# A gated recurrent layer on one core: who prepares tables, centred weights and low halves in the opening

## The edit

The change touches the opening, that is what comes ahead of the loop and step 0 of it, and the buffers that it shares with the loop.

- `tokens_by_time`, 13 small copies that turn the cosine, sine, count and causal tables together with PE, goes from VectorE to ScalarE, right behind `exp_k(0, 0)`. Its DMAs go ahead of the first context tile and have a semaphore of their own. `fold` stays on VectorE, and moves ahead.
- `centre` is cut in two. The mean (`mean`) stays on VectorE, the subtraction goes to GpSimd in four pieces per unit, behind all router products. Router products have three buffers instead of two.
- The low halves of units o0 and o1 go from VectorE to GpSimd (`lo_half`). For these, ScalarE's `split_unit` first scales the f32 stage in place and then writes the high half from it.
- `scale_of` loses two operations: the guard goes into `spread`, the factor 2^14 into `ones` (1/2^14) and the constants.
- On ScalarE, step 0 has its splits in another order, and unit 7's is at the end of the step. On VectorE, `lo_unit(3)` goes into step 0. PE waits for units o0 and o1 in step 1, not 0.
- `sg`, `o_sb`, `g_split` and `squares` change places in `work`, and with them a wait on `s_up` goes and one on `s_ss` comes.

The diff, cut to its core:

```diff
-        sg = work[:, 0:C]
-        o_sb = work[:, C:2 * C]
+        o_sb = work[:, 0:C]
...
-        g_split = work[:, 6 * C:7 * C].bitcast(F16)
+        g_split = work[:, C:2 * C].bitcast(F16)
...
-        squares = work[:, 6 * C:7 * C]
+        sg = work[:, 6 * C:7 * C]
         tmp = work[:, 7 * C:8 * C]
+        squares = tmp
...
-        routed = (x_ring[:, 3, :], tmp)
+        routed = (x_ring[:, 3, :], tmp, v)
...
@@ PE: step, and the code ahead of the loop
                     if opening(i):
                         for r in range(5, 9):
                             bound_row(r)
-                        pe.wait_ge(s_rw, 8)
+                        pe.wait_ge(s_rw, 7)
                         route_products(i)
...
                         for g in range(2):
-                            unit_ready(i, UO + g)
                             values_ready(i, g)
                             values(i, g)
                 if prev:
                     for g in range(2):
+                        unit_ready(p, UO + g)
...
-            for n in range(3):
-                bound_row(n)
+            bound_row(0)
             rows_by_time(turn[:, P:P + 2 * DK + 1], 2 * DK + 1, 1)
             rows_by_time(causal_m[:, :], P, 3)
...
-            pe.wait_ge(s_tc, 8)
+            pe.wait_ge(s_tc, 7)
+            for n in range(1, 3):
+                bound_row(n)
...
@@ ACT: tokens_by_time is new here (13 copies), called between exp_k(0, 0) and bound_unit(0)
-                for part in (slice(0, UW // 2), slice(UW // 2, UW)):
-                    A(hi_of(u)[:, part], stage_of(u)[:, part], ACT.Copy, scale=sw[:, u:u + 1]).then_inc(s_whi, 1)
+                for h, part in enumerate((slice(0, UW // 2), slice(UW // 2, UW))):
+                    if u < UO:
+                        A(hi_of(u)[:, part], stage_of(u)[:, part], ACT.Copy, scale=sw[:, u:u + 1]).then_inc(s_whi, 1)
+                    else:
+                        A(stage_of(u)[:, part], stage_of(u)[:, part], ACT.Copy, scale=sw[:, u:u + 1]).then_inc(s_wst, 1)
+                        act.wait_ge(s_wst, 2 * (u - UO) + h + 1)
+                        A(hi_of(u)[:, part], stage_of(u)[:, part], ACT.Copy).then_inc(s_whi, 1)
...
@@ ACT: step
                 if main:
+                    copy_v(i, 0)
+                    act.wait_ge(s_qtp, i + 1)
+                    A(q_sb, ps_t[0][:, :], ACT.Copy).then_inc(s_qt, 1)
                     if opening(i):
                         split_unit(4)
-                    copy_v(i, 0)
-                    if opening(i):
-                        split_unit(5)
-                    act.wait_ge(s_qtp, i + 1)
-                    A(q_sb, ps_t[0][:, :], ACT.Copy).then_inc(s_qt, 1)
                     copy_v(i, 1)
-                    if opening(i):
-                        split_unit(6)
                     act.wait_ge(s_ktp, i + 1)
                     A(k_sb, ps_t[1][:, :], ACT.Copy).then_inc(s_kt, 1)
+                if opening(i):
+                    split_unit(5)
+                    silu_gate(i, 0)
+                    split_unit(6)
                 if nxt:
                     polynomial(n)
-                if main:
-                    if opening(i):
-                        split_unit(7)
-                        wait_lo(act, UO + 1)
+                if main and not opening(i):
                     silu_gate(i, 0)
...
                 if nxt2:
                     exp_k(i + 2, (slot + 2) % 4)
+                if opening(i):
+                    split_unit(7)
...
@@ DVE: scale_of, mean (of centre), step, and the order ahead of the loop
-                V.tensor_scalar(diag[n % 2], ident[:, :], mx[:, u:u + 1], None, ALU.mult).then_inc(s_diag, 1)
+                V.tensor_scalar(diag[n % 2], ident[:, :], mx[:, u:u + 1], TINY, ALU.mult, ALU.max).then_inc(s_diag, 1)
...
-                V.tensor_scalar(mx[:, u:u + 1], mx[:, u:u + 1], TINY, None, ALU.max).then_inc(s_sm, 1)
-                dve.wait_ge(s_sm, 3 * count - 2)
                 V.reciprocal(sw[:, u:u + 1], mx[:, u:u + 1]).then_inc(s_sm, 1)
-                dve.wait_ge(s_sm, 3 * count - 1)
-                V.tensor_scalar(sw[:, u:u + 1], sw[:, u:u + 1], top, None, ALU.mult).then_inc(s_sm, 1)
...
                 after(dve, s_wcentred, m)
-                V.tensor_reduce(w_mean, rows, AX_X, ALU.add).then_inc(s_wmean, 1)
...
-                V.tensor_tensor(rows, rows, w_mean.rearrange("p (r o) -> p r o", o=1).to_broadcast([P, KC * H // 2, DV]),
-                                ALU.subtract).then_inc(s_wcentred, 1)
+                V.tensor_reduce(w_mean, stage_of(u).rearrange("p (r d) -> p r d", d=DV), AX_X, ALU.add).then_inc(s_wmean, 1)
+                dve.wait_ge(s_wmean, m + 1)
+                V.tensor_scalar(w_mean, w_mean, 1.0 / DV, None, ALU.mult).then_inc(s_mean_sub, 1)
...
                     denominator_scan(n)
+                if main and opening(i):
+                    lo_unit(3)
...
+                    after(dve, s_ss, i)
                     rotate(dve, V, i, 0, q_sb, rot_q, s_r1q, s_rq)
...
                 if main:
-                    if opening(i):
-                        lo_unit(6)
                     same(i)
...
-                if main and opening(i):
-                    lo_unit(7)
...
-            tokens_by_time()
...
             h_low(0)
+            mean(UV)
             lo_unit(1)
             set_scale(2)
             set_scale(3)
-            route_chunk(2)
-            route_chunk(3)
-            centre(UV)
-            for m in range(4, 8):
+            for m in range(2, 8):
                 route_chunk(m)
+            mean(UV + 1)
             split_route_weights()
-            centre(UV + 1)
...
-            lo_unit(3)
...
@@ POOL: new functions, step, and the order ahead of the loop
+            def centre(u):
+                m = u - UV
+                pool.wait_ge(s_mean_sub, m + 1)
+                pool.wait_ge(s_wsum, u + 1)
+                pool.wait_ge(s_wprod, 4 * (m + 1))
+                for c in range(4):
+                    rows = stage_of(u)[:, c * C:(c + 1) * C].rearrange("p (r d) -> p r d", d=DV)
+                    last = G.tensor_tensor(rows, rows, per_head(w_mean, c * H, (c + 1) * H, DV), ALU.subtract)
+                last.then_inc(s_wcentred, 1)
+
+            def lo_half(u, h):
+                part = slice(h * UW // 2, (h + 1) * UW // 2)
+                pool.wait_ge(s_whi, 2 * u + h + 1)
+                pool.wait_ge(s_wlo, 2 * u + h)
+                G.tensor_tensor(lo_of(u)[:, part], stage_of(u)[:, part], hi_of(u)[:, part], ALU.subtract).then_inc(s_wlo, 1)
...
+                if opening(i):
+                    lo_half(UO, 0)
                 if nxt:
                     second_scale(n)
+                if opening(i):
+                    lo_half(UO, 1)
                 if nxt2:
                     first_scale(i + 2)
                     exp_kv(i + 2)
+                if opening(i):
+                    lo_half(UO + 1, 0)
+                    lo_half(UO + 1, 1)
...
             router_products(1)
-            pool.wait_ge(s_tc, 8)
+            centre(UV)
+            centre(UV + 1)
+            pool.wait_ge(s_fold, 1)
```

More of the change, by code:

```diff
@@ L205, in flamingo_layer @@
             ("max_done", "wsum_done", "bound_diag", "bound_row", "wbound_all", "wscale_done", "whi_done", "wlo_done"))
+        s_tables = sem("tables_loaded")
         s_router, s_base = sem("router_loaded"), sem("base_done")
@@ L228, in flamingo_layer @@
         s_dlp, s_dlc, s_dl = sem("logits_matmul"), sem("logits_copied"), sem("route_logits")
+        s_hsc, s_fold, s_mean_sub = sem("h_scale"), sem("fold_done"), sem("mean_ready")
+        s_wst = sem("stage_scaled")
         s_rw, s_rws = sem("route_weights"), sem("route_weights_scaled")
@@ L341, in _ @@
                 sp.dma_start(dst, src).then_inc(s_const, 16)
+            for dst, src in ((causal_m[:, :], causal), (cos2[:, :], cos_rows), (sin2[:, :], sin_rows),
+                             (cnt_c[:, :], count_rows)):
+                sp.dma_start(dst, src).then_inc(s_tables, 16)
             load_v(0)
@@ L344, in _ @@
             load_unit(1)
+            for dst, src in ((x_ring[:, 2, :], router[0:1, :].to_broadcast([P, C])),
+                             (x_ring[:, 3, :], router[1:2, :].to_broadcast([P, C]))):
+                sp.dma_start(dst, src).then_inc(s_router, 16)
             sp.wait_ge(s_x, 16)
             load_x(1, 1)
[L347 to L351, removed]
             for u in range(2, 8):
@@ L595, in _, with tokens_by_time @@
             A(sgn[:, 0:KC], cw1, ACT.Abs).then_inc(s_ca, 1)
+            def tokens_by_time():
+                act.wait_ge(s_tables, 16 * 4)
+                A(turn[:, P:P + DK], cos2[:, :], ACT.Copy).then_inc(s_tcc, 1)
+                A(turn[:, P + DK:P + 2 * DK], sin2[:, :], ACT.Copy).then_inc(s_tcc, 1)
+                act.wait_ge(s_tcc, 2)
+                A(turn[:, P + 2 * DK:P + 2 * DK + 1], cnt_c[:, :], ACT.Copy).then_inc(s_tc, 1)
+                act.wait_ge(s_tp, 1)
```

(66 more changed lines are left out.)

## What the kernel has to compute

```python
x = x + tanh(g_xattn) * wkv(time_decay, time_first, layernorm(x), ctx)   # a recurrence over the 512 steps
h = layernorm(x)                                   # (batch and length change places: attention runs over the 8)
h = silu(h_prev * conv_w[:, 0] + h * conv_w[:, 1])
q, k, v, g = silu(h @ Wq), h @ Wk, h @ Wv, h @ Wg  # Wq, Wk 1024x512; Wv, Wg 1024x1024
q, k = rotary(q), rotary(k)                        # 16 heads, 32 dims of q and k, 64 of v
scores = softmax(einsum('bhld,hdr->bhlr', v, router_w))   # 2 routes
onehot = one_hot(argmax(scores))
norm = 1 / cumsum(onehot)
qk = (q * scores * onehot * norm) @ (k * onehot)^T * 32 ** -0.5, lower triangle
o = qk @ v
o = (o - mean(o)) / sqrt(var(o) + 1e-5)            # per head
x = x + tanh(g_ffn) * ((silu(g) * o) @ Wout)       # Wout 1024x1024
```

## The kernel as it stood

| what | value |
|---|---|
| time, median of 3 runs | 1722.92 us (1722.74 to 1723.07) |
| the profiled execution | 1723.12 us, span in the trace 1721.3 us |
| PE busy | 1584.1 us, 92% of the span |
| DVE busy | 1457.5 us, 85% |
| ACT busy | 754.0 us, 44% |
| POOL busy | 661.9 us, 38% |
| chain that ended last, by engine | PE 87%, DVE 8%, issue 2%, ACT 1%, POOL 1% |
| PE busy in 0 to 180 us / DVE busy in 0 to 180 us | 60.0 us / 151.9 us |
| PE busy in 180 to 200, 200 to 220, 220 to 260, 260 to 310 us | 20.00, 19.75, 40.00, 50.00 us |

### Its profile

One profiled execution on the slowest core, in us unless ns is written; L12 is line 12 of the kernel. 1 busy time (PEld: TensorE's weight loads), 2 busy tenths in 40 slices (PEclk: granted clock), 3 DMA queues, 4 the chain that ended last, 5 costly groups with the idle time before them and its releaser, 6 DMA issues.

```text
span 1721.3 us, 37826 instructions
## 1 busy us (share of the span) xinstructions
PE 1584.1 (92%) x15863; PEld 824.3 (48%) x15863; DVE 1457.5 (85%) x2014; ACT 754.0 (44%) x965; POOL 661.9 (38%) x716
## 2 busy tenths in 40 slices
PE   0425999999999999999999999999999999999996
PEld 0112455555555555555555555555555555555552
DVE  7889888888898888888998888888988888889832
ACT  4825444444434444444444444444344444444420
POOL 1421344433344444333344444333444443333421
PEclk9957999999999999999999999999999999999998
DMA  9500011110010111111101111100101111101000
GB/s 270 198 13 1 26 38 38 38 38 26 26 36 28 37 38 38 38 30 29 32 27 37 38 38 38 38 26 26 37 26 38 38 38 38 35 26 30 14 14 25
DMA packets 23417, 70.78 MB, mean 41 GB/s; under 512 B 2256, under 2 KB 2512, under 8 KB 23248
## 3 DMA queue, kind: packets, MB, share of 16 engines
q1 hardware_dynamic: 23248, 68.37, 13.7%
HBM read 51.59 MB, written 16.78 MB: 40 GB/s over the span
## 4 chain that ended last, share of the span: by engine, by line
PE 87%; DVE 8%; issue 2%; ACT 1%; POOL 1%; DMA 0%; SPq 0%; POOLq 0%; DVEq 0%; ACTq 0%
PE ps_g L388 25%; PE ps_g L389 25%; PE ps_g L392 25%; PE ps_o L549 4%; PE ps_t L380 3%; PE ps_o L380 2%; DVE big L795 2%; PE ps_t L534 1%; DVE seg L867 1%; PE ps_s L534 1%; PE ps_t L486 1%; DVE big L836 1%; PE ps_s L511 0%; DVE seg L858 0%; ACT big L612 0%
## 5 line engine op out<-in xcount | busy, mean ns | idle before, releaser
L388 PE MATMUL ps_g<-big,h_hi 128*128 128x512 f16 x1536 | 586.1, 382 | 6.2 <-DVE h_lo L1037 5.9
L389 PE MATMUL ps_g<-big,h_hi 128*128 128x512 f16 x1536 | 585.4, 381 | 0.0
L392 PE MATMUL ps_g<-big,h_lo 128*128 128x512 f16 x1536 | 585.1, 381 | 0.0
L392 PEld LDWEIGHTS ps_g<-big,h_lo 128*128 128x128 f16 x1536 | 150.9, 98 | 183.5 <-issue 3.9
L388 PEld LDWEIGHTS ps_g<-big,h_hi 128*128 128x128 f16 x1536 | 153.6, 100 | 174.4 <-issue 10.8
L389 PEld LDWEIGHTS ps_g<-big,h_hi 128*128 128x128 f16 x1536 | 150.9, 98 | 165.2 <-issue 3.5
L1193 POOL TENSOR_TENSOR small<-small 128x1 f32<-128x1 f32 x64 | 14.3, 223 | 560.9 <-DVE small L852 560.8
L388 PE MATMUL ps_g<-big 128*128 128x512 f16 x512 | 195.1, 381 | 0.7 <-DVE big L926 0.7
L389 PE MATMUL ps_g<-big 128*128 128x512 f16 x512 | 194.5, 380 | 0.0
L392 PE MATMUL ps_g<-big 128*128 128x512 f16 x512 | 194.4, 380 | 0.0
L1212 POOL TENSOR_TENSOR vx<-vx,ek 128x1024 f32<-128x1024 f32 x32 | 75.4, 2355 | 288.2 <-ACT ek L621 278.3
(11 more groups left out here) (173 smaller groups left out, 2853.9 us busy)
## 6 DMA issues: line engine op xcount, KB each, us to landing
x_ring<-in_x SPq DMA_DIRECT2D x32, 512.0 KB
vx<-in_ctx SPq DMA_DIRECT2D x32, 512.0 KB
out<-x_ring SPq DMA_DIRECT2D x32, 512.0 KB
big<-in_wv SPq DMA_DIRECT2D x2, 2048.0 KB, 21.2
big<-in_wg SPq DMA_DIRECT2D x2, 2048.0 KB, 20.8
big<-in_wout SPq DMA_DIRECT2D x2, 2048.0 KB, 20.1
big<-in_wq SPq DMA_DIRECT2D x1, 2048.0 KB, 14.4
big<-in_wk SPq DMA_DIRECT2D x1, 2048.0 KB, 19.7
```

The source lines that it names most:

```text
L388: nc.tensor.matmul(dst[:, :], hi, hi_of(u)[:, kc * HALF:(kc + 1) * HALF], start=(kc == 0), stop=False)
L389: nc.tensor.matmul(dst[:, :], hi, lo_of(u)[:, kc * HALF:(kc + 1) * HALF], start=False, stop=False)
L392: last = nc.tensor.matmul(dst[:, :], lo, hi_of(u)[:, kc * HALF:(kc + 1) * HALF], start=False, stop=(kc == KC - 1))
```

## On the chip

| | before | after |
|---|---|---|
| median | 1722.99 us | 1738.73 us |
| lowest to highest | 1722.74 to 1723.80 us | 1737.37 to 1739.03 us |
| span of the profiled execution | 1721.3 us | 1736.8 us |

The account below looks back on a forecast made before the run. VectorE sets the pace until the matrix engine becomes gapless near 180 us; of 27 us saved about 5 remain ahead of h, but step 1's coefficients come 5 us later: 1723 + 5 = 1728, predicted as 1727 us, 1713 to 1737.

Parts of the forecast that it names:

- the opening alone decides: Matrix engine works almost without a gap from loop step 1, near 180 us; before that VectorE sets the pace.
- the 27 us taken off VectorE: Work leaving VectorE: table copies 5.4 us, two centrings 8.9, two pairs of low halves 9.6, guard operations about 3.
- the 10 us put on the exclusion: Eight centring pieces and the low halves on GpSimd still hold VectorE up, some 10 us.
- the 8 us put on the wait for the centring: Second mean waits for the first centring, behind all router products on GpSimd: 8 us of idle VectorE.
- the one on h: Step 0: recurrence's output gains next to nothing, only unit 7's low half, 4.8 us, is saved; h 3 us earlier.
- 5 us later than before: Step 1's signs and coefficients, which the matrix engine needs, come 5 us later than in the kernel before.
- 5 us at this point: Ahead of the next h: 27 - 10 - 8 - 4 leaves about 5 us of gain.
- its 1728 us: Kernel time from step 1's later signs and coefficients: 1723 + 5 = 1728 us; the stated prediction is 1727.
- o1's split, 7.8 us, ahead of step 1's squares: Unit 7's split on ScalarE, 7.8 us, precedes step 1's squares, which begin near 185 us; VectorE waits for them.
- GpSimd's two low halves of o1: On GpSimd two low halves, about 9 us, still stand ahead of the head factors.
- the four passes instead of two: On ScalarE an output unit's split becomes four passes instead of two, 7.8 us instead of 3.9.

## Afterwards

### Why the prediction was right in its direction and wrong in its size

The change moved work from VectorE to ScalarE and GpSimd while the weights are prepared. The forecast was 1727 us, 1713 to 1737; measured were 1738.73 us against 1722.99 before, beyond the upper end.

**The cause.** The loss comes from where step 0's new work stands, in ScalarE's program above all. The split of unit o0 (ScalarE's scaling of its weights and writing of its high half) was put behind the silu of the gate's first half, and that silu waited 13.8 us for PE's gate projection, whose first matmuls started at 148.9 us, behind VectorE's coefficients of step 0. The recurrence's polynomial stands behind both, so VectorE idled 13.3 us for it. Then the split of unit o1, 7.8 us, stood ahead of ScalarE's squares of step 1 (for the norm of each head), and VectorE idled 10.7 us for those before it went on to the signs and coefficients of the routes, which PE needs for the attention. With o0's split ahead of the gate's silu alone the kernel took 1733.70 us. With o1's split besides in two halves in ScalarE's idle times, and GpSimd's low halves ordered to match, it took 1723.73 us: 5.0 + 10.0 = 15.0 of the 15.7 us, with not one operation less. How the 10.0 us divide between ScalarE's order and GpSimd's was not measured. With all of step 0 put back, and the rest of the change kept, it took 1722.64 us.

**What held.** PE works almost without a gap from 220 us on in the kernel after (399.58 of 400 us busy from 400 to 800), so the opening alone decides; the forecast said so. It also said that of the 27 us taken off VectorE little would reach the end, since VectorE and GpSimd exclude each other and the second mean waits for the first centring. Both are in the trace. Against the 10 us put on the exclusion stand 8.8 ahead of the loop: two low halves on VectorE took 7.95 us instead of 4.80 while GpSimd multiplied, and small operations took 6.9 us instead of 1.3 while it centred. Against the 8 us put on the wait for the centring stand 6.3, with 4.3 more for router products. With the part ahead of the loop alone the kernel took 1722.64 us, so it gained next to nothing. The Trainium skill, SBUF — State Buffer, in the section on who interferes with whom, states that a port pair of the on-chip memory shared by the two engines is an exclusive lock, held for a whole instruction, and that a VectorE instruction with two inputs from that memory contends with GpSimd's reads, as does a copy or scaling in one of its two-port modes, while a reduction never does. The trace agrees: VectorE's 128x1024 router reductions took 1.21 to 1.22 us each beside GpSimd's products, and a mere 64-column copy took 3.90 us beside a GpSimd low half in the run with o1's low halves in step 1.

**The step that failed** is the one on h: the forecast said that o0's split "stands ahead of the polynomial, so the recurrence's output gains next to nothing", and that with the saved low halves h comes 3 us earlier. The split was priced by its own four passes. But what ended last ahead of it was the gate projection, and the output started 9.2 us later (157.80 to 167.03). The 4.8 us of o1's low halves saved behind it made up half of that, and h came 4.5 us later. That is 7.5 of the 9.4 us by which step 1's last coefficients came later than the forecast had them (5 us later than before, against 14.4). The forecast's own sum also left 5 us at this point where it went on with 3, and its 1728 us became 1727, both without a reason given.

**What the forecast had of the second half.** It put o1's split, 7.8 us, ahead of step 1's squares with nothing to hide it, and this held: the squares started 12.2 us later than before, 4.5 of them from h and 7.7 from the split. That the kernel got slower, as forecast, was therefore not luck. It also named GpSimd's two low halves of o1 in that place, but added nothing for them; beside the second of them VectorE's copy of 64 columns behind the squares took 2.48 us instead of 0.37, and from the squares to the last coefficients 2.3 us more passed than before. That makes up the 14.4 us of the coefficients: 4.5 + 7.7 + 2.3, but for rounding. Nor did the forecast have a term for what PE does behind a long wait. PE waited 9.0 us for the signs, began with them 14.6 us later than before (210.80 against 196.24 us), and ran its first matmuls behind them at 0.63 us instead of 0.38, which is worth some 1.3 us: 15.9 in all, against the 15.7 us measured.

**The passes.** The forecast gave the four passes instead of two as a reason of its own. With two passes and the order of the change the kernel took 1735.04 us, so they are worth 3.7 of the 15.7 us in that place. In ScalarE's idle times the four cost nothing that could be measured (1723.73 us, and 1723.47 for the kernel before beside it).

**What stays open.** The single shares depend on order: the wait for GpSimd's low halves is worth some 2.3 us on the chain of the kernel after, and 8.6 us once the splits are out of the way and the low halves stand in step 1 (1730.90 us with them, 1722.34 us without). The kernel with the splits in idle time is no faster than before, although its coefficients come 1.3 us earlier: there PE reached the signs at 197.25 us (196.24 before) without waiting, since it had started step 1 only at 178.76 (178.32 before), behind the low halves of h, which took 3.39 us instead of 1.42 beside GpSimd. Whether an order that keeps GpSimd away from h would make the kernel faster than before wasn't tried.

### What to carry to other kernels

When work moves to an idle engine, find its new place in that engine's program and ask what the instruction ahead of it waits for: here the recurrence's output came 9.2 us later with a split of 7.8 us behind a silu that waited 13.8 us for another engine, and 6.5 us of that came back with the split in front of the silu. Behind it, ask who waits for the next instruction: an engine that is busy 44% of the time can still set the pace for the few operations that others need at once. Work moved from VectorE to GpSimd came free here only where VectorE was reducing (1.21 to 1.22 us each beside GpSimd's products), adding from PSUM (0.67 us each for 128x512 beside a product, 0.68 without one), or waiting in the meantime; some 17 us taken off it ahead of the loop gained nothing that can be measured (1722.64 us with that part of the change alone, 1723.2 us before).

### What the runs showed of the hardware

Small operations pay the most for GpSimd's long ones: VectorE's scalings, additions and copies of 16 to 128 columns, 0.2 to 0.4 us by themselves, took 0.9 to 3.9 us, and each ended within 0.2 us of the end of a GpSimd instruction. GpSimd's own pair of low halves (128x2048 each) was stretched from 8.30 to 11.31 us, beside VectorE's scan and its addition of 1024 columns. A GpSimd subtraction of a per-head mean took 1.87 us for 128x1024 (7.47 us for four), the router product of the same size 2.35 us; VectorE took 4.43 us for the four together.
